# Softmax denominators divided with channels on partitions instead of after a transpose, in a fused attention and feed-forward block

## The diff under test

The products of step n stay with channels on partitions. The ones that make the denominators lie in every second column of the values' stack, so each even row of the products is a channel and the odd row behind it is that head's denominator. Two DMA transfers a step move the 64 even rows and the 64 odd rows into `gathered`, planes 0 and 1. Every two steps VectorE takes the reciprocal of plane 1 (128x512), multiplies plane 0 by it, and the hi and lo parts are made from that; the eight transposes per two steps and the turns in the pair buffers are gone. The copy out of the bank is made into two buffers in turn, and for the last three steps by VectorE. The projection of a sequence comes one step later. The last two steps' division goes in two halves of 256 tokens, and the last sequence's store in two.

```diff
+DVE_COPIES = STEPS - 3
+        gathered = sb("gathered", [P, 2, C, T])
-        denom = [sb(f"denom{n}", [P, TT, HG]) for n in range(2)]
-            pv_sb = sb("pv_sb", [P, T], at=pb)
+            pv_sb = [sb(f"pv_sb{n}", [P, T], at=pb) for n in range(2)]
...
+            def gather_pv(n):
+                i, g = n // G, n % G
+                c, first = g // 2, HALF * (g % 2)
+                sp.wait_ge(s_pve, n + 1)
+                if i:
+                    sp.wait_ge(s_atl, C * (i - 1) + c + 1)
+                for odd in range(2):
+                    sp.dma_start(gathered[first:first + HALF, odd, c, :],
+                                 pv_sb[n % 2][odd:P:2]).then_inc(s_mv[n % 2], 16)
...
-                pool.memset(v_st[n][:, :, :, HD:HD + 1], 1.0).then_inc(s_vz, 1)
+                pool.memset(v_st[n][:, :, :, 1:32:2], 1.0).then_inc(s_vz, 1)
-                pool.tensor_copy(v_st[g % 2][:, :, :, 0:HD],
+                pool.tensor_copy(v_st[g % 2][:, :, :, 0:32:2],
...
+            def attn_hi(i, c, tokens=slice(0, T)):
+                act.wait_ge(s_norm, C * i + c + 1 + (tokens.start > 0))
+                act.copy(attn_t[0][:, c, tokens], gathered[:, 0, c, tokens]).then_inc(s_ate, 1)
...
+            def copy_pv(n):
+                dve.wait_ge(s_pv, n + 1)
+                dve.wait_ge(s_mv[n % 2], 32 * (n // 2))
+                dve.tensor_copy(pv_sb[n % 2][:], bank[PV_BANK]).then_inc(s_pve, 1)
+            def reciprocal(i, c, tokens=slice(0, T)):
+                for n in range(2):
+                    dve.wait_ge(s_mv[n], 32 * (C * i + c + 1))
+                dve.reciprocal(gathered[:, 1, c, tokens], gathered[:, 1, c, tokens]).then_inc(s_den, 1)
+            def normalise(i, c, tokens=slice(0, T)):
+                dve.wait_ge(s_den, C * i + c + 1 + (tokens.start > 0))
+                dve.tensor_tensor(gathered[:, 0, c, tokens], gathered[:, 0, c, tokens], gathered[:, 1, c, tokens],
                                   ALU.mult).then_inc(s_norm, 1)
...
+            def attn_lo(i, c, tokens=slice(0, T)):
+                dve.wait_ge(s_ate, C * i + c + 1 + (tokens.start > 0))
+                if c == 0 and i:
+                    dve.wait_ge(s_pair, filled("y", i - 1, 1))
+                dve.tensor_tensor(attn_t[1][:, c, tokens], gathered[:, 0, c, tokens],
+                                  attn_t[0][:, c, tokens].bitcast(F32), ALU.subtract).then_inc(s_atl, 1)
...
-                    if u == 0 and n > 0 and n % G == 0:
-                        turned_attn(n // G - 1, 1)
-                    if u in (2, 3) and n > 0 and n % G == 0:
+                    if u == 0 and n > 1 and n % 2 == 1:
+                        attn_lo((n - 3) // G, (n - 3) % G // 2)
+                    if u in (2, 3) and n > G and n % G == 1:
                         add_attention(n // G - 1, u - 2)
-                    if u == 4 and n >= 0 and n % G == G - 1:
-                        turned_attn(n // G, 0)
-                    if u == 4 and n >= 0:
-                        normalise(n)
+                    if u == 3 and n >= DVE_COPIES:
+                        copy_pv(n)
+                    if u == 3 and n > 0 and n % 2 == 0:
+                        reciprocal((n - 2) // G, (n - 2) % G // 2)
+                    if u == 4 and n > 0 and n % 2 == 0:
+                        normalise((n - 2) // G, (n - 2) % G // 2)
...
-            turned_attn(B - 1, 1)
+            halves = [slice(o * D, o * D + D) for o in range(2)]
+            for tokens in halves:
+                reciprocal(B - 1, C - 1, tokens)
+                normalise(B - 1, C - 1, tokens)
+            for tokens in halves:
+                attn_lo(B - 1, C - 1, tokens)
...
                     if n:
-                        pe.wait_ge(s_norm, n)
+                        pe.wait_ge(s_pve, n)
...
-            def turn_pv(n):
-                pe.wait_ge(s_pve, n + 1)
-                for t in range(TT):
-                    last = pe.transpose(bank[PV_BANK][:, t * P:(t + 1) * P], pv_sb[:, t * P:(t + 1) * P], ident[:])
-                last.then_inc(s_ot, 1)
-            def turn_attn(i, c):
...
-                    if u in (2, 3) and n > 0 and g == 0:
+                    if u in (2, 3) and n > G and g == 1:
+                        pe.wait_ge(s_atl, C * i)
                         project_pair(i - 1, u - 2)
```

More of the change, by code:

```diff
@@ L106, in build @@
         hl1 = sb("hl1", [P, 2, 4, T], F32R)
-        sb("spare", [P, 2 * 1024])
+        gathered = sb("gathered", [P, 2, C, T])
         stats = sb("stats", [P, TT, 6])
@@ L137, in build @@
         with ExitStack() as pb:
-            attn = sb("attn", [P, C, TT, P], at=pb)
-            attn_t = [sb(f"attn_t_{part}", [P, C, TT, P], F32R, at=pb) for part in "hl"]
-            pv_sb = sb("pv_sb", [P, T], at=pb)
+            attn_t = [sb(f"attn_t_{part}", [P, C, T], F32R, at=pb) for part in "hl"]
+            pv_sb = [sb(f"pv_sb{n}", [P, T], at=pb) for n in range(2)]
             probs = [{t: sb(f"probs{n}_{t}", [P, HG, width(t)], at=pb) for t in range(TT)}
@@ L187, in build @@
         s_pv, s_pve = sem("pv_done"), sem("pv_copied")
-        s_ot, s_den, s_norm = sem("pv_turned"), sem("denominator_ready"), sem("attn_ready")
+        s_mv = [sem(f"pv_gathered{n}") for n in range(2)]
+        s_den, s_norm = sem("denominator_ready"), sem("attn_ready")
         s_atl = sem("attn_t_lo_ready")
-        s_at, s_ate, s_y, s_ye, s_out = (sem("attn_turned"), sem("attn_t_hi_ready"), sem("wo_done"),
-                                         sem("y_ready"), sem("out_stored"))
+        s_ate, s_y, s_ye, s_out = sem("attn_t_hi_ready"), sem("wo_done"), sem("y_ready"), sem("out_stored")
         def w_chunk(n):
@@ L213, in build @@
                     pair_order.append(("s1", n + 3, u))
-                if u == 0 and n > 0 and n % G == 0:
-                    pair_order.append(("turn", n // G - 1, 1))
-                if u in (2, 3) and n > 0 and n % G == 0:
+                if u in (2, 3) and n > G and n % G == 1:
                     pair_order.append(("y", n // G - 1, u - 2))
@@ L219, in build @@
                     pair_order.append(("max", n + 2, 0))
-                if u == 3 and n >= 0 and n % G == G - 1:
-                    pair_order.append(("turn", n // G, 0))
-        pair_order += [("y", B - 1, 0), ("turn", B - 1, 1)]
+        pair_order.append(("y", B - 1, 0))
         place = {key: at for at, key in enumerate(pair_order)}
@@ L313, in store_y @@
             def store_y(i):
[L314 to L320, removed]
+                for k in range(2):
+                    sp.wait_ge(s_free[buffer("y", i, k)], earlier("y", i, k) + 1)
+                sp.dma_start(out_t[i], res[:, TT * i:TT * i + TT, :]).then_inc(s_out, 16)
+            def gather_pv(n):
[7 more added lines that the diff above has]
+                                 pv_sb[n % 2][odd:P:2]).then_inc(s_mv[n % 2], 16)
             store_parts(0)
@@ L339, in _ @@
                     (store_q, store_k)[n % 2](B - 1, n // 2)
-                if i > 0 and g == 0:
+                gather_pv(n)
+                if i > 0 and g == 1:
                     store_y(i - 1)
-            store_y(B - 1)
-            sp.wait_ge(s_out, 16 * B)
+            for o in range(2):
+                t = slice(2 * o, 2 * o + 2)
+                sp.wait_ge(s_ye, o + 1)
+                sp.dma_start(out_t[B - 1, :, t], res[:, TT * (B - 1) + 2 * o:TT * (B - 1) + 2 * o + 2, :]).then_inc(s_out, 16)
+            sp.wait_ge(s_out, 16 * (B + 1))
         @block.gpsimd
@@ L537, in turned_max @@
                 act.copy(m_t[:], pair[b][0:2 * HG * TT, 0, 0:P]).then_inc(s_free[b], 1)
[L539 to L542, removed]
+            def attn_hi(i, c, tokens=slice(0, T)):
+                act.wait_ge(s_norm, C * i + c + 1 + (tokens.start > 0))
+                act.copy(attn_t[0][:, c, tokens], gathered[:, 0, c, tokens]).then_inc(s_ate, 1)
             def copy_pv(n):
                 act.wait_ge(s_pv, n + 1)
-                act.copy(pv_sb[:], bank[PV_BANK]).then_inc(s_pve, 1)
+                if n >= 2:
+                    act.wait_ge(s_mv[n % 2], 32 * (n // 2))
+                act.copy(pv_sb[n % 2][:], bank[PV_BANK]).then_inc(s_pve, 1)
             turned_max(0)
@@ L560, in _ @@
                                            ACT.Exp, scale=SCALE).then_inc(s_exp, 1)
-                    if u == 0 and n > 0 and n % G == 0:
-                        turned_attn(n // G - 1, 1)
                     if u == 1 and n + 2 < STEPS:
                         turned_max(n + 2)
-                    if u == 3 and n >= 0:
+                    if u == 3 and 0 <= n < DVE_COPIES:
                         copy_pv(n)
-                    if u == 3 and n >= 0 and n % G == G - 1:
-                        turned_attn(n // G, 0)
-            turned_attn(B - 1, 1)
+                if n > 0 and n % 2 == 0:
+                    attn_hi((n - 2) // G, (n - 2) % G // 2)
+            for o in range(2):
+                attn_hi(B - 1, C - 1, slice(o * D, o * D + D))
```

(26 more changed lines are left out.)

## The program it belongs to

```python
B, T, D = x.shape            # 4, 512, 256; H = 16 heads of hd = 16
xn = layernorm(x)
q, k, v = heads(xn @ Wq.T), heads(xn @ Wk.T), heads(xn @ Wv.T)
q, k = rotary(q), rotary(k)
att = softmax(einsum('bhqd,bhkd->bhqk', q, k) / sqrt(hd) + causal_mask)
attn = einsum('bhqk,bhkd->bhqd', att, v)   # back to (B, T, D)
ffn = fp8_dot(gelu(fp8_dot(xn, w_gating[0])) * fp8_dot(xn, w_gating[1]), w_linear)
out = x + attn @ Wo.T + ffn                # everything float32 but the ffn
```

## Where the time went without the edit

| | us |
|---|---|
| median of 3 runs (lowest to highest) | 341.02 (339.8 to 346.74) |
| the profiled execution's own time | 339.88 |
| its span in the trace | 338.0 |
| busy: TensorE, VectorE, ScalarE, GpSimd | 270.1, 250.6, 188.9, 96.3 |

### Profiler output for the unedited kernel

One profiled execution on the slowest core, in us unless ns is written; L12 is line 12 of the kernel. 1 busy time (PEld: TensorE's weight loads), 2 busy tenths in 40 slices (PEclk: granted clock), 3 DMA queues, 4 the chain that ended last, 5 costly groups with the idle time before them and its releaser, 6 DMA issues. The chain is left out here.

```text
span 338.0 us, 5807 instructions
## 1 busy us (share of the span) xinstructions
PE 270.1 (80%) x2176; PEld 166.9 (49%) x2176; DVE 250.6 (74%) x400; ACT 188.9 (56%) x348; POOL 96.3 (28%) x135
## 2 busy tenths in 40 slices
PE   1456394997799599839699998899988999789973
PEld 1243272775586476425354554475544655455442
DVE  2999979799889957997767887668876688776022
ACT  3678347448448524510457776457765577656840
POOL 4654551133024111300023332123321233212420
PEclk9995879799699789975858999799997999999999
DMA  7930000255995335100033666525444244401001
GB/s 241 386 126 0 4 5 0 68 195 166 178 174 200 143 124 198 53 0 4 1 85 78 187 186 185 135 68 99 95 93 93 87 92 88 90 4 62 4 0 64
DMA packets 21379, 34.31 MB, mean 101 GB/s; under 512 B 1756, under 2 KB 8540, under 8 KB 21352
## 3 DMA queue, kind: packets, MB, share of 16 engines
q1 hardware_dynamic: 21352, 33.94, 36.7%
HBM read 18.94 MB, written 14.68 MB: 99 GB/s over the span
## 5 line engine op out<-in xcount | busy, mean ns | idle before, releaser
L558 ACT ACTIVATE probs<-pair_g 128x512 f32<-128x512 f32 (+2 forms) x128 | 64.6, 531 | 31.8 <-PE pair_g L1030 29.6
L429 POOL TENSOR_SCALAR_AFFINE_SELECT probs<-probs 128x512 f32<-128x512 f32 x64 | 40.6, 635 | 135.7 <-ACT probs L558 134.4
L675 DVE TENSOR_REDUCE m_neg<-pair_x 128x2 f32<-128x768 f32 (+3 forms) x53 | 57.1, 1078 | 18.4 <-PE pair_x L880 18.3
L1030 PE MATMUL pair_g<-q_st,k_st 50*128 50x512 f32 (+3 forms) x160 | 52.0, 390 | 12.9 <-DVE m_neg L675 6.6
L675 DVE TENSOR_REDUCE m_neg<-pair_y 128x2 f32<-128x1024 f32 (+3 forms) x40 | 39.8, 995 | 12.1 <-PE pair_y L880 11.8
L1061 PE MATMUL pair_u<-probs,v_st 128*32 128x128 f32 (+3 forms) x512 | 46.5, 462 | 0.6 <-DVE attn L786 0.5
L399 POOL TENSOR_TENSOR qk<-rot 128x512 f32<-128x512 f32 x16 | 23.6, 1472 | 80.2 <-DVE rot L651 80.2
L558 ACT ACTIVATE probs<-pair_u 128x512 f32<-128x512 f32 x64 | 33.2, 519 | 18.1 <-PE pair_u L1030 17.3
L893 PE MATMUL pair_x<-k_st,q_st 48*128 48x512 f32 (+3 forms) x138 | 38.6, 395 | 3.2 <-DVE m_neg L675 3.2
L1030 PEld LDWEIGHTS pair_g<-q_st,k_st 50*128 50x128 f32 x160 | 27.2, 196 | 26.6 <-DVE m_neg L675 7.8
L860 PE MATMUL pair_x<-w_qkv_h,xn_t_h 128*128 128x512 f32 x32 | 17.5, 547 | 17.0 <-DVE xn_t_l L597 11.8
(11 more groups left out here) (132 smaller groups left out, 610.6 us busy)
## 6 DMA issues: line engine op xcount, KB each, us to landing
q_scr<-hl SPq DMA_DIRECT2D x24, 256.0 KB
k_scr<-hl SPq DMA_DIRECT2D x24, 256.0 KB
q_st<-q_scr SPq DMA_DIRECT2D x32, 192.0 KB, 4.5
k_st<-k_scr SPq DMA_DIRECT2D x32, 192.0 KB, 5.0
res<-L_attn_x SPq DMA_DIRECT2D x4, 512.0 KB, 3.5
out<-res SPq DMA_DIRECT2D x4, 512.0 KB, 3.0
w_raw_gu<-L_ffn_w_gating SPq DMA_DIRECT2D x2, 512.0 KB, 5.3
w_raw_gu<-L_ffn_w_gating SPq DMA_DIRECT2D x1, 1024.0 KB, 8.2
```

Source lines behind the costliest of these rows:

```text
L429: pool.affine_select(diag, diag, [[0, HG], [1, P]], ALU.is_ge, 0.0, base=0, channel_multiplier=-1).then_inc(s_sel, 1)
L558: act.activation(probs[(n + 1) % 2][tile][:, 2 * o + p:2 * o + p + nh, :], bank[S2_BANK[v % 3]][:, 0:nh * w].rearrange("p (h q) -> p h q", ...
L675: dve.tensor_reduce(heads, scores, AX.X, ALU.max, negate=True).then_inc(s_free[b], 1)
L1030: done = pe.matmul(bank[S2_BANK[v % 3]][:, hh * w:(hh + 1) * w], k_st[g][part, p + hh, j * P:(j + 1) * P], q_st[g][part, p + hh, j * P:T], ...
```

## Measured

The kernel now needs 7.6% more time.

| | before | after |
|---|---|---|
| median, us | 341.48 (339.8 to 346.74) | 367.02 (364.79 to 368.2) |
| ratio, 95% interval | | 1.076 (1.069 to 1.082) |
| span of the profiled execution, us | 338.0 | 364.9 |
| mean granted clock of TensorE, share of 2.4 GHz | 0.907 | 0.835 |
| busy: TensorE, VectorE, ScalarE, us | 270.1, 250.6, 188.9 | 275.6, 275.1, 185.8 |

A forecast was written before the change was run, and what follows sets the result against it. TensorE was taken to bound the attention stage, with VectorE deciding how much gain stays: 341 - 6 (steps) - 3 + 1 (end) = 333 us, or 325 with a quick reciprocal. Forecast 332 us, range 322 to 339.

The forecast's parts named there:

- The duration of the reciprocal: On VectorE every two steps: 5.7 ns an element if that is a rate, estimated 3.1 us for 512; held likelier than not.
- rises to 8.9 us a step, in lumps that hold up the score buffers: Attention steps: with a 3.1 us reciprocal, VectorE's busy time goes from 7.7 to 8.9 us a step, unevenly.
- a gain of 0.5 us a step: Attention steps with the slow reciprocal: each gains about 0.5 us, 6 us in all.
- 11 us of gain with a quick reciprocal: Attention steps: about 11 us gained if the reciprocal's surplus time is a fixed cost and not a rate per element.
- 6 us with a slow one: Attention steps: total gain if the reciprocal costs 5.7 ns an element, 3.1 us for 512.
- TensorE is the limit: Attention stage: TensorE bounds it, busy 100.5 of 112 us between 195 and 307 us, VectorE 82.8.
- 1.0 us a step: Attention steps: transposes taken off TensorE, 1.0 us a step; with waits removed too, it comes down to 9.0 us.
- The end was forecast 2 us shorter: From 307 us: 3 us less from copies leaving ScalarE and an unwaiting last product, 1 us more after that product.
- the estimate of 1.6: At the end, after the last product: each of the two half reciprocals takes 1.6 us.
- the estimate of 2.5: At the end, after the last product: the gather takes 2.5 us, below the last store's 3.
- The strongest way to the other side: Attention steps: each 3.1 us reciprocal stalls TensorE fully and gathers land late behind stack loads, 349 us; slower had chance 0.09.

## Review

### Why the prediction was wrong

The main cause of the slowdown is the reciprocal on VectorE: 3.34 us for 128x512, every second step, in the middle of the score reductions that TensorE waits for. Put alone into the kernel before, with nothing else of the change, it took that kernel from 341.7 to 370.7 us; replaced in the changed kernel by a quick maximum (division left out), it brought 367.0 us down to the level of the kernel before (lowest executions 340.7 against 340.2 us). Each of the six reciprocals among the score reductions costs twice: TensorE stands still for 2.8 to 3.4 us, and its granted clock falls to 0.50 and stays there for 4 to 10 us behind the stop. Idle matmuls in the gap, which keep the clock at 1.00 and leave the reciprocal as it was, gave 14.3 us back (352.7 us). The medians of the runs make a sum: the layout with a quick operation and a full clock is worth -3.6 us (341.5 to 337.9), the reciprocal in place of the quick operation +14.8 us (to 352.7), the clock behind the stops +14.3 us (to 367.0). The sum is rough by an estimated 1 us, since the runs are of several sessions (the kernel before had medians of 341.5, 341.7 and 341.9 us in them) and the two kernels with idle matmuls have 5 and 15 of them in a gap.

Point by point:

- The duration of the reciprocal was read rightly. From one row, 16 elements in 0.25 us, the prediction worked out 5.7 ns an element and 3.1 us for 512; measured are 6.2 ns and 3.34 us. The Trainium skill, in "VectorE: DVE Perf Modes", section "First, the fixed hardware budget", says that the reciprocal is an iterative divide with a repeat count of 8; the trace agrees that it is far slower than a product of the same size, 3.34 against 0.68 us. If that meant eight cycles an element at 0.96 GHz, the clock in the same page's "Specifications", 512 elements would take an estimated 4.3 us; the measured time is below that.
- The step that failed is the next one: VectorE "rises to 8.9 us a step, in lumps that hold up the score buffers", from which the prediction took a gain of 0.5 us a step. It set averages side by side (8.9 us of VectorE, 9.0 of TensorE, 10.4 for the step). All that it put for the lumps is the difference between its 11 us of gain with a quick reciprocal and its 6 us with a slow one, 5 us in all or 0.8 us for each of six, and it has no working. Measured over four steps with two reciprocals, each cost 4.8 us (50.4 us with them, 40.8 with a quick operation and a full clock), 2.0 of that for the longer stop and 2.8 for the clock. What the averages hide: TensorE has two score buffers and goes on for about 1.4 us after VectorE turns to something else, but the score reduction that has to follow takes 1.2 us of that by itself. So next to nothing is left, and the whole length of an added operation becomes a stop: 3.34 us gave 3.36 us, 0.95 us gave 0.98. Only in the kernel before with the reciprocal added, where TensorE had matmuls of a projection ready, did 3.34 us give 1.6. What VectorE has idle elsewhere in the step does not help. The same work in four pieces of 0.94 us, with a score reduction behind each, took 351.7 us.
- The clock was missing altogether. The kernel before already had it: behind two of its three stops of 1.34 us, at 212 and 254 us, the clock is 0.50 for 3.4 us, which puts the windows from 213 to 223 us and from 253 to 263 us, each with a projection in it, at 0.83 where the plain steps have 1.00, and its page showed such slices. They were passed over. The Trainium skill, in "TensorE: Matmul & The Clock Gate", section "What's actually happening", says that the throttled state is the default and that activity releases it; the trace agrees in so far as the clock fell around the stops and stayed up when idle matmuls filled them, but activity did not release it at once: it stayed at 0.50 for the 8 us behind a stop with TensorE busy for all 8.
- "TensorE is the limit" and its 1.0 us a step were wrong for most steps. Plain steps took 8.64 us before and 8.62 after, without their transposes. The 10.4 us a step that the prediction measured is an average over plain steps and those with a projection (14.7 and 10.3 us). A busy share of 90% did not mean that TensorE's work sets the step: a plain step held 8.11 us of its work before and 7.81 after, and was as long. That the handing to and fro of the two score buffers with VectorE sets it is argued, not shown. Even with a quick operation and a full clock the change was worth 3.6 us, where the prediction had put 16 (341 to 325; its own terms, 341 - 11 - 3 + 1, make 328, so 13). Twelve steps gained 6.0 us there (123.5 to 117.5) and not 11.
- The end was forecast 2 us shorter. From the copy of step 12 to the end it grew from 32.1 to 43.7 us. With the quick maximum in place of the reciprocals it took 33.6 us, so 1.5 us of the growth is the new layout's, and 10.1 us hang on the reciprocals: one more stop, of 2.8 us, with its clock, a last copy that waits 1.5 us behind VectorE's other work, and two halves of 1.76 us (the estimate of 1.6 held). The gather took 2.7 us (the estimate of 2.5 held).
- The transfers were rightly judged harmless: in the steps no reciprocal waited for them, only the last one, for 3.4 us. The changed kernel with the quick operation still has all of them and its lowest time is 0.5 us from that of the kernel before. TensorE did wait there for two other transfers, 1.6 and 1.4 us, for which it never waited before; that the new ones delayed them is possible and not shown.
- The strongest way to the other side, as the prediction put it, was that the reciprocal stops TensorE by its whole length each time; that is what happened. Its 349 us is near what the kernel took with the clock held up (352.7 us). It was treated as the unlikely case. It also counted late gathers that didn't occur and left out the clock, half of the cost, so that its 349 comes near 352.7 is in part luck.

### What to carry to other kernels

Before a long operation is put on an engine that hands buffers to and fro with TensorE, add to its duration the operations on that engine that must follow it before TensorE gets a buffer back, and compare the sum with the work that TensorE still has, not with the idle share of the engine: the excess stops TensorE. Here 0.95 us and a reduction of 1.2 us stood against 1.4 us of work and made a stop of 0.98 us. Price a stop twice, once for its length and once for the matmuls at half clock behind it, and read the price from stretches of the same trace where the clock has already fallen. Divide in the layout in which there are few denominators: the reciprocal of 16 elements and the broadcast product cost 0.67 us a step before the change, the gathered layout spent 3.34 us every two steps on denominators that are each repeated 16 times.

### What the runs showed of the hardware

- Stops much shorter than the reciprocal's lowered the clock as well: 0.98 us with the quick operation, and 0.31 and 1.15 us with the pieces, which were followed by 12 us at 0.51 with TensorE busy for 11.7 of them. Equal stops did not always do it: one of 0.99 us with the quick operation, one of 1.15 us with the pieces and one of 1.34 us in the kernel before had the clock at 1.00 behind them. What decides between them no run here shows. Reciprocals in pieces and idle matmuls behind whole ones came out alike, 351.7 and 352.7 us, the one with the clock low, the other with it full.
- A product of 128x512 between two tiles in SBUF took 0.68 us behind the reciprocal and 1.02 us on average in the kernel with the quick operation. In the six places among the steps GpSimd was still at work when the product started, and its copy of 128x256, which began before the product ended, took 0.87 to 0.88 us, where it takes 0.42 in the changed kernel with the reciprocal. There the product had no instruction of GpSimd beside it in any of its seven places. No run here isolates what the two engines share.
